# Graph attention by masked counts as the stationary side, with 16-bit tables of weighted projections

**Profiler page.** The page is one execution under the profiler, slowest core; times in us unless marked ns, Lnnn a source line. Parts: engine busy times, 40 slices in busy tenths (PEclk is TensorE's granted clock), DMA queues, the critical chain, the costliest instruction groups (busy, mean ns, idle before and its releaser), DMA issues.

```text
span 1039.1 us, 12880 instructions
## 1 busy us (share of the span) xinstructions
PE 954.8 (92%) x4849; PEld 548.8 (53%) x4849; DVE 604.8 (58%) x1052; ACT 389.9 (38%) x578; POOL 10.4 (1%) x40
## 2 busy tenths in 40 slices
PE   4778999999999999999999998774899999958998
PEld 3556566556655655665566565442344444424565
DVE  6994532262235875443544458877577777776522
ACT  7441511231131114344244334420776677614200
POOL 3000000000000000000000000000000000000000
PEclk9899999999999999999999999987899999988999
DMA  5230032112212230322223110012000000006011
GB/s 195 40 58 16 1 106 51 38 73 50 51 22 82 51 62 1 102 51 42 81 41 51 23 40 1 1 31 82 3 0 1 1 0 1 1 0 112 1 51 51
DMA packets 80038, 43.25 MB, mean 42 GB/s; under 512 B 74720, under 2 KB 74720, under 8 KB 78048
## 3 DMA queue, kind: packets, MB, share of 16 engines
q1 hardware_dynamic: 79968, 42.28, 16.2%
HBM read 21.30 MB, written 2.62 MB: 23 GB/s over the span
## 4 chain that ended last, share of the span: by engine, by line
PE 77%; DVE 18%; ACT 3%; issue 1%; DMA 1%; SPq 0%; DVEq 0%
PE rst L1218 31%; PE agg L1123 29%; PE agg L1266 14%; DVE AH L730 3%; DVE WV L937 2%; DVE HN L727 2%; DVE WV L861 1%; DVE tds L868 1%; PE rst L1290 1%; PE agg L1095 1%; DVE WV L638 1%; DVE HN L680 1%; DVE X L653 1%; DVE HN L850 1%; DVE stat L656 1%
## 5 line engine op out<-in xcount | busy, mean ns | idle before, releaser
L1123 PE MATMUL agg<-AT,HN 125*128 125x417 bf16 (+1 forms) x1680 | 302.3, 341 | 14.5 <-DVE HN L680 13.4
L1123 PEld LDWEIGHTS agg<-AT,HN 125*128 125x128 f16 (+1 forms) x1680 | 163.4, 98 | 149.9 <-DVE HN L680 13.6
L1218 PE MATMUL rst<-WV,HT 128*125 128x512 f16 x840 | 194.1, 381 | 0.0
L1218 PE MATMUL rst<-WV,HN 128*125 128x512 f16 x840 | 192.7, 379 | 0.0
L1266 PE MATMUL agg<-WV,HN 125*65 125x512 f32 (+1 forms) x480 | 176.0, 517 | 6.2 <-DVE WV L937 6.2
L937 DVE SCALAR_TENSOR_TENSOR WV<-WV,fac,AT 125x1250 f32<-125x1250 f32 x80 | 121.0, 1521 | 57.4 <-PE agg L1266 47.9
L1218 PEld LDWEIGHTS rst<-WV,HN 128*125 128x125 f16 x840 | 114.7, 136 | 66.6
L1218 PEld LDWEIGHTS rst<-WV,HT 128*125 128x125 f16 x840 | 115.0, 138 | 65.5 <-issue 1.2
L519 ACT ACTIVATE WV<-HN,fac 125x1250 f32<-125x1250 f32 x80 | 113.9, 1429 | 51.6 <-DVE WV L937 51.6
L1266 PEld LDWEIGHTS agg<-WV,HN 125*65 125x65 f32 x480 | 64.1, 138 | 109.0 <-issue 94.8
L638 DVE SCALAR_TENSOR_TENSOR WV<-rst,unscale,BB 125x512 f32<-125x512 f32 x70 | 52.6, 751 | 115.8 <-PE rst L1218 115.5
(11 more groups left out here) (161 smaller groups left out, 593.1 us busy)
## 6 DMA issues: line engine op xcount, KB each, us to landing
RW<-weights SPq DMA_DIRECT2D x15, 1024.0 KB, 6.8
X<-x SPq DMA_DIRECT2D x5, 512.0 KB, 7.0
out<-X SPq DMA_DIRECT2D x10, 256.0 KB, 2.0
BB<-biases SPq DMA_DIRECT2D x8, 256.0 KB, 3.6
HT<-HN SPq DMA_TRANSPOSE x70, 3.1
HN<-attn SPq DMA_DIRECT2D x2, 256.0 KB, 3.4
WV<-edges SPq DMA_DIRECT2D x1, 313.0 KB, 3.0
abias<-attn_b SPq DMA_DIRECT2D x1, 4.0 KB, 3.5
```

Source lines behind the costliest of these rows:

```text
L1123: ins = nc.tensor.matmul(agg[:, 0, 512 * i:512 * i + hi - lo], HP[0:P, k, w, bass.ds(128 * f, 128)], counts[0:P, k, lo:hi], start=(start a ...
L1218: ins = nc.tensor.matmul(out_ap, sides[s][:, w, k, (128 if s == 0 else P) * m:(128 if s == 0 else P) * m + P], weights16[s][:, v, k, :], s ...
```

**Old kernel.**

- median of three runs: 1041.28 us
- the profiled execution: 1040.96 us, span 1039.1 us
- TensorE matmul busy: 954.8 us (92%), 4,849 instructions
- TensorE weight load busy (overlaps): 548.8 us (53%)
- VectorE busy: 604.8 us (58%)
- ScalarE busy: 389.9 us (38%)
- GpSimd busy: 10.4 us (1%)
- chain that ended last: TensorE 77%, VectorE 18%, ScalarE 3%

**Reference program.**

```python
def _L2_gnn_ref(x, edge_index, Ws, Wb, a_w, a_b):
    v_src, v_tgt = edge_index[0], edge_index[1]
    for h in range(8):
        Wx = x @ Ws[h] + Wb[h]                      # 1250 x 64
        s = Wx[v_tgt] @ a_w[h, :64] + Wx[v_src] @ a_w[h, 64:] + a_b[h]
        s = leaky_relu(s, negative_slope=0.2)
        alpha = segment_softmax(s, v_tgt, n)
        outs.append(segment_sum(alpha[:, None] * Wx[v_src], v_tgt, num_segments=n))
    return stack(outs, axis=1).reshape(n, -1)
```

**Modification.** The attention's sum over edges is split into a flat part and a masked part. Where the score of an edge is above zero the weight is a product of exponentials of the source alone and of the target alone, and else a product of their 0.2-th powers. `table(k)` holds, for every source node and head, two float16 parts of the projections times either source factor (with a denominator column each). The flat part is `AT` (stationary, 128 columns) by the 0.2 table of four heads (260 columns); the masked part uses `mask(h, k)`: ScalarE writes `relu(BIG * (ts + td))` in bfloat16, VectorE takes the minimum with the counts, and the result is the stationary side against both tables of the head (130 columns). The sums come out with nodes on partitions, so that `store_sums` and the transposes back are gone. `add_head` combines them: (flat - masked flat) * ratio + masked.

The scores come from the features times folded weights (`W @ a`, three bfloat16 parts), folded and loaded in stage 2, where the squares of the projection weights are summed by column too. Rows of target scores go through a DRAM tensor and are read back onto all partitions. In stage 6, GpSimd takes the low parts of the first eight tiles and ScalarE the normalisation. After the last head, statistics and features go bank by bank. Stationary sides of layer products are 128 columns wide, not 125.

```diff
-WIDE = 40.0
+WIDE = 12.0
+BIG = 2.0 ** 40
+ALL_BANKS = [(0, 3, 3), (3, 1, 1)]
+BY_BANK = [(0, 1, 3), (1, 1, 3), (2, 1, 3), (3, 1, 1)]
...
+        def mask(h, k):
+            home, i = (HTb, k) if h % 2 == 0 and k < 8 else (RWb, k - 8) if h % 2 == 0 else (AHb, k) if k < 9 else (RWb, 2)
+            return home[:, SLOT * i:SLOT * i + SLOT]
+        def table(k):
+            home, at = (WV, TABLE * k) if k < 7 else (RW, TABLE * (k - 7)) if k < 9 else (HN, 9600)
+            return home[:, at:at + TABLE].bitcast(F16).rearrange("p (w h s n) -> p w h s n", w=2, h=HEADS, s=2)
...
@@ sync @@
                 if e > 1:
                     sp.wait_ge(s_wlo, sum(mats[:e]))
+                if e == 3:
+                    sp.dma_start(raw(0), weights[2 * 6]).then_inc(s_wg, 16)
+                    sp.wait_ge(s_wac, 1)
+                    sp.wait_ge(s_sqg, 1)
                 if e == 8:
-                    sp.wait_ge(s_wx, T)
+                    sp.wait_ge(s_unit, T * HEADS)
...
@@ gpsimd @@
+            for m in range(T - 2):
+                pool.wait_ge(s_hi, T * 6 + m + 1)
+                nc.gpsimd.tensor_tensor(HP[0:P, m, 1, :], Vb[0:P, m % 2, :], HP[0:P, m, 0, :], ALU.subtract).then_inc(s_hp, 1)
...
@@ scalar @@
+            def excess(h, k):
+                act.wait_ge(s_rows[h % 2], 16 * (h // 2 + 1))
+                if h >= 2:
+                    act.wait_ge(s_unit, T * (h - 1))
+                nc.scalar.activation(mask(h, k)[0:P, 0:N], rows[0:P, h % 2, :], ACT.Relu, bias=fac[0:P, 4, k, h:h + 1]).then_inc(s_r, 1)
             def attention():
...
+                for i in range(T):
+                    table_high(T + i)
+                    excess(2 * i // T, 2 * i % T)
+                    excess(2 * i // T, 2 * i % T + 1)
+                    if i in (HALF - 1, T - 1):
+                        load_rows(2 + i // HALF)
+                for h in range(2, HEADS):
                     for k in range(T):
-                        nc.scalar.activation(slots[0:P, j % 4, :], rows[0:P, h % 2, :], ACT.Relu, bias=fac[0:P, 3, k, h:h + 1],
-                                             scale=fac[0:P, 1, k, h:h + 1]).then_inc(s_r, 1)
+                        excess(h, k)
+                    if h + 2 < HEADS:
+                        load_rows(h + 2)
...
@@ vector @@
+            def masked_counts(j):
+                h, k = divmod(j, T)
+                dve.wait_ge(s_r, j + 1)
+                c = mask(h, k)[0:P, 0:N]
+                nc.vector.tensor_tensor(c, c, AT[0:P, k, :], ALU.min).then_inc(s_cm, 1)
+            def add_head(h, group, fl):
+                q, nq, nr = group
+                a, b = 3 * q, 3 * q + nq * nr
+                sums = sums_of(h, q, nq, nr)
+                of = lambda ap: ap.rearrange("p (q r) n -> p q r n", r=nr)
+                sh = of(SH[0:P, a:b, :])
+                dve.wait_ge(s_unit, T * h + b)
+                fl(nc.vector.tensor_tensor(sh, of(WX[0:P, a:b, h, :]), sums[:, :, :, 1, :], ALU.subtract))
+                fl(nc.vector.tensor_tensor(SH[0:P, a:b, :], SH[0:P, a:b, :], fac[0:P, 3, a:b, h].unsqueeze(2).broadcast_to([P, b - a, 65]), ALU.mult))
+                fl(nc.vector.tensor_tensor(sh, sh, sums[:, :, :, 0, :], ALU.add))
+                fl(nc.vector.tensor_scalar(den[0:P, a:b], SH[0:P, a:b, DH], 1e-30, kinv[0:P, h:h + 1], ALU.max, ALU.mult))
+                fl(nc.vector.reciprocal(den[0:P, a:b], den[0:P, a:b]))
+                fl(nc.vector.tensor_tensor(SH[0:P, a:b, 0:DH], SH[0:P, a:b, 0:DH], den[0:P, a:b].unsqueeze(2).broadcast_to([P, b - a, DH]), ALU.mult))
+                to = X[0:P, a:b, DH * h:DH * h + DH]
+                nc.vector.tensor_tensor(to, to, SH[0:P, a:b, 0:DH], ALU.add).then_inc(s_post, b - a)
+                dve.wait_ge(s_post, T * h + b)
+            def edge_weights_masked():
...
+                for t in range(T):
+                    if t + 1 < T:
+                        weighted(T + t + 1)
+                    dve.wait_ge(s_pr, T + t + 1)
+                    table_low(T + t)
+                    masked_counts(2 * t)
+                    masked_counts(2 * t + 1)
+                    dve.wait_ge(s_bt, t + 1)
+                    nc.vector.tensor_copy(WX[0:P, t, :, :].rearrange("p (b h) n -> p b (h n)", b=2), base_of(t)[0:P]).then_inc(s_be, 1)
...
+                for h in range(HEADS - 1):
+                    for group in ALL_BANKS:
+                        add_head(h, group, fl)
+                    if h + 2 < HEADS:
+                        for k in range(T):
+                            masked_counts(T * (h + 2) + k)
+                normalise_sums(lambda group: add_head(HEADS - 1, group, fl))
...
@@ tensor @@
             def sum_neighbours(e):
                 a = averaging(e)
+                if e == 3:
+                    pe.wait_ge(s_cnr, 1)
...
             def attend():
+                pe.wait_ge(s_tab, T)
+                pe.wait_ge(s_fac, 1)
+                for t in range(T):
+                    if t >= 4:
+                        pe.wait_ge(s_be, t - 3)
+                    for k in range(T):
+                        for half in range(2):
+                            for w in range(2):
+                                ins = nc.tensor.matmul(base_of(t)[:, half].rearrange("p (h n) -> p h n", n=65),
+                                                       ATf[0:P, N * k + P * t:N * k + P * t + 128],
+                                                       table(k)[0:P, w, 4 * half:4 * half + 4, 1, :],
+                                                       start=(k == 0 and w == 0), stop=(k == T - 1 and w == 1))
+                    ins.then_inc(s_bt, 1)
+                pe.wait_ge(s_be, T)
                 for h in range(HEADS):
+                    if h >= 2:
+                        pe.wait_ge(s_post, T * (h - 1))
+                    for t in range(T):
+                        for k in range(T):
+                            if t == 0:
+                                if h == 0:
+                                    pe.wait_ge(s_tab, T + k + 1)
+                                pe.wait_ge(s_cm, T * h + k + 1)
+                            for w in range(2):
+                                ins = nc.tensor.matmul(ps[:, 4 * (h % 2) + t // 3, 130 * (t % 3):130 * (t % 3) + 130],
+                                                       mask(h, k)[0:P, P * t:P * t + 128],
+                                                       table(k)[0:P, w, h].rearrange("p s n -> p (s n)"),
+                                                       start=(k == 0 and w == 0), stop=(k == T - 1 and w == 1))
+                        ins.then_inc(s_unit, 1)
```

More of the change, by code:

```diff
@@ L39 @@
 SLOPE = 0.2
-WIDE = 40.0
+WIDE = 12.0
+BIG = 2.0 ** 40
+DEN = 2.0 ** 14
+SLOT = 1256
+TABLE = 1040
+RAW = 2080
 RATIO_MAX = 50.0
@@ L202, in gnn_kernel, with sums_of, base_of @@
         aps = rst[:, :, :].bitcast(BF16)[:, :, 0:5 * 126].rearrange("p s (k n) -> p s k n", k=5)[:, :, :, 0:P]
-        rhop = [rst[:, i, :].rearrange("p (t n) -> p t n", t=4)[:, :, 0:P] for i in range(2)]
+        td_rows_p = ps[:, 2, 0:P]
+        td_dram = nc.dram_tensor("score_rows", (HEADS, N), F32, kind="Internal").ap()
+        def sums_of(h, q, nq, nr):
+            at = 4 * (h % 2) + q
+            return ps[0:P, at:at + nq, 0:130 * nr].rearrange("p q (r s n) -> p q r s n", r=nr, s=2)
+        def base_of(t):
+            return ps[:, 2 * (t % 4):2 * (t % 4) + 2, 0:260]
         nups = [rst[:, 1 - i, 0:65 * 7].rearrange("p (t n) -> p t n", n=65) for i in range(2)]
@@ L295, in gnn_kernel @@
         s_st = sem("output_stored")
-        b_after = [16 * sum(0 if i == 0 else 4 if i == GAT_E else 1 for i in range(e + 1)) for e in STAGES]
+        b_after = [16 * sum(i not in (0, GAT_E) for i in range(e + 1)) for e in STAGES]
         w_after = [16 * sum(0 if i == 0 else 1 if i == GAT_E else 2 for i in range(e + 1)) for e in STAGES]
@@ L333, in _ @@
                     sp.wait_ge(s_hp, T * e)
[L334 to L338, removed]
+                if e != GAT_E:
+                    sp.dma_start(BB[:, :], biases[e - 1:e, :].broadcast_to([128, D])).then_inc(s_b, 16)
+                else:
+                    sp.wait_ge(s_tdc, 1)
+                    sp.dma_start(td_dram.rearrange("h (t n) -> (h t) n", t=T), td_rows[0:T * HEADS, :]).then_inc(s_tdw, 16)
             for m in range(T):
@@ new lines, in rectified @@
+            def rectified(groups):
+                for g, (q, nq, nr) in enumerate(groups):
+                    a, b = 3 * q, 3 * q + nq * nr
+                    act.wait_ge(s_var, g + 1)
+                    nc.scalar.activation(moments[0:P, a:b, 2], moments[0:P, a:b, 1], ACT.Sqrt).then_inc(s_dev, 1)
+                    act.wait_ge(s_shift, T + b)
+                    for m in range(a, b):
+                        if m >= 4:
+                            act.wait_ge(s_hp, T * GAT_E + m - 3)
+                        nc.scalar.activation(VT[0:P, m % 4, :], X[0:P, m, :], ACT.Relu, bias=moments[0:P, m, 3:4],
```

(180 more changed lines are left out.)

315 lines of the change are left out of this document (179 added, 136 removed).

**Effect.** Faster: a run takes 4.2% less time than it did.

The changed kernel takes 997.53 us (median of four runs, 995.87 to 998.98) against 1041.29 us: a ratio of 0.958, 95% interval 0.956 to 0.960. The forecast was 989 us, 970 to 1015. The profiled execution has a span of 995.3 us, 43.8 less than before.

What follows compares the result with a forecast made beforehand. TensorE's fp32 columns were taken to bound the attention, at 2.2 us a pair. From 1041 us, 55 saved (last features at 896 against 951) and 3 given back for column norms make about 989 us, range 970 to 1015.

Steps and rivals of the forecast that it cites:

- the main cause: Attention before: bound by TensorE's fp32 columns, 2.2 us a pair, above ScalarE's 1.43 and VectorE's 1.52.
- The price of a short product: Masked attention products: a 130-column matmul with its 128-column load takes 0.060 to 0.065 us, 12.5 us a head.
- the way to slower: Masked sums: each load-and-matmul pair takes 0.11 us, 176 us in all, time about 1,062 us; chance of slower 0.10.
- Who sets the pace of the later heads: Attention from the third head on: ScalarE's excess rows set the pace at 14.3 us a head.
- The length of the products: Attention: first flat product near 728, flat sums end near 771, two heads near 796, six more near 881.
- the tail: After the last head: statistics and features follow bank by bank and end about 15 us later, 896 against 951.
- what the third layer gives back: Third layer: the wait for column norms gives back about 3 us.
- The start: Ahead of the attention: scores and earlier loads save some 20 us, first tables cost 18; first flat product near 728.

**Why the prediction was right.**

**The direction, and the main cause.** The forecast said that TensorE's fp32 columns bounded the attention, at 2.2 us for each pair of head and source tile (a head took 23.7 us), and that 16-bit products would free it. That is the main cause of the 44 us, and it is shown: the kernel before, with only the type of its two attention operands changed to float16, took 996.4 us, where the whole change took 997.5. There a head fell from 23.7 to 18.7 us, with VectorE's edge weights as the main limit. The change reaches nearly the same time by another sum: it pays 47.4 us for flat sums and then 13.5 us a head. Its products take 151.3 us from first to last, those of the old layout in float16 143.9 us; the whole change wins those 7 us back ahead of the attention. So the swapped sides and the tables bought two-part precision in 16-bit operands at about the price of one part in the old layout; they did not buy more time.

**The price of a short product.** The forecast took 0.060 to 0.065 us for a load of 128 columns with a product of 130, from eight transposes in 0.60 us, and named 0.11 us as the way to slower. Measured were 11.61 us for the first head's 200, 0.058 each, and with both other engines relieved 78.47 us for 1,380, 0.057 each. The Trainium skill's page "TensorE: Matmul & The Clock Gate" (section "Back-to-back issue gap") gives 81 ns for a sustained product of 128 columns with its load; the trace disagrees, and the measurement decides. An estimate by the same section's formula for the isolated gap, N / 2.4 + 2.5 ns with N = 130, is 57 ns, and the trace agrees with that. (The forecast's time for the slower case, 1,062 us, is not what its terms add up to: 176 us in place of 110 for the masked sums gives 1,055.)

**Who sets the pace of the later heads.** The forecast said ScalarE, at 14.3 us a head, with VectorE at 12.5. The name was wrong and the size a little off. VectorE's 7.2 us of minima and 6.3 us of sums come to 13.5 us. ScalarE's ten rows take 12.9 us a head: a row is recorded with 1.33 us where it was 1.43 before, and rows follow each other every 1.24 us, which the forecast, multiplying the recorded length, left out. Halving the minimum gave 4.7 us and put ScalarE on the chain at 12.9 us a head; halving the excess too gave 16.0 us and put TensorE there at 11.4. Leaving out half of the masked products from the third head on gave 1.5 us at most. The three engines lie within 2.1 us a head.

**The length of the products.** The forecast was 728 to 881 us, the trace has 726.9 to 878.2. The slower flat sums (47.4 for 43, since the first 28 products took 5.0 us, at a granted clock of 0.64 after 11.4 us in which TensorE had waited, where later ones take 3.35, and 0.114 us each for 0.108) and the faster heads cancel.

**The mis-sized term: the tail.** The forecast had statistics and features by bank end 15 us after the last product, against 28 before, 13 us saved. None was: the last tile of features is ready 26.0 us after the last product (904.2), against 26.2 before (948.8), and from the last product to the last stage's layer products it is 61.1 us, against 60.5. TensorE does start that stage's neighbour products sooner, 7.7 us after its last product and not 16.0, but then takes 32.3 us for the 120 that took 23.3. VectorE alone makes the last head's sums, statistics, scales and low parts of a bank, 6.4 to 7.8 us a bank, and TensorE's next products of three tiles wait for each: 6.1 us in four waits after the first product, and the first two groups of 18 products ran at a granted clock of 0.56 and 0.67 (5.8 and 5.0 us for 3.4). The forecast named the overlap and didn't add up VectorE's work. VectorE also came to it late, at 873.9 us, because it was still adding the head before, while the first three tiles' products had ended at 870.3. Taking the tail in groups of nine and one instead cost only about 3 us more, so that is all that the order by bank is worth.

**The second: what the third layer gives back.** The forecast was 3 us for TensorE's wait for the column norms. The wait was 2.9 us in the trace, but the products began 3.9 us later than before (the rest is the products that sum the squares), and the first 120 then took 23.3 us for 21.6, at a lowered clock (0.93 in that stretch), so 5.7 us were lost. With the norms in another bank and no wait the kernel took 992.0 us, 5.6 us less, with the clock at 1.00. That clock varies from execution to execution: the profiled one of the kernel with the tail in one group, the same up to there, had the same wait, kept 1.00 and lost nothing behind it.

**The start.** The forecast let savings in the scores (20 us) and the cost of the first tables (18 us) nearly cancel, which gives 2 us, and went on with 6, first product at 728. It is 726.9, in spite of the 5.7 us above: 12.8 us less between the two. The chain shows that a 3.5 us wait for a late bias transfer and the score products and sums of ten tiles on VectorE are gone from it; this part was read, not tested by a run.

**The sum, and the luck in it.** By place the forecast had +3 for the third layer, -6 to the first product, -36 for the products and -13 for the tail, -52 in all. It came out as +5.7 - 12.8 - 37.3 + 0.6 = -43.8 us. The tail and the third layer were 16 us worse than forecast; the start, by 7 us, and the products, by 2, were better. The forecast gave no reason for those 7 us: that it missed by 8 us and not by 16 is luck, though 16 us, about 1,005 us, would have lain in its range too.

**What to carry to other kernels.**

Before restructuring products that bound a stage, price the cheap half of the change by itself: here the operands' type alone, in the old layout and with the low parts left out, gave all of the gain, and the rest of the rewrite has to be judged by its precision, not by its time. When one engine goes from 23 to 11 us of work in a step, read the next two engines at once: VectorE and ScalarE stood at 17.6 and 16.5 us, and every cut below that needs both of them. A tail that is reordered for overlap is still as long as the serial work of the engine that does it, so add up that engine's work per piece before counting on the overlap.

**What the runs showed of the hardware.**

- What a 2.9 us wait of TensorE costs behind it isn't fixed. In the changed kernel's profiled execution the 120 products after it took 23.3 us, at a granted clock of 0.93 (0.58 in the first 2.7 us, so for part of them the lower level, 1.2 GHz, and 1.00 from 293 us on). In the profiled execution with the tail in one group the same wait left the clock at 1.00, and the products took 21.6 us.
- The granted clock also fell where TensorE was off the path: with half of the masked products left out it was 0.75 to 0.83 of full speed in the heads' windows, and a head still took 13.5 us. With float16 operands in the old layout it was 0.72 to 0.81; there 3.9 us a head of the chain lie on TensorE (eight transposes take 1.67 us of it, 0.85 before), so that it may have cost something, which no run separates.
- Stationary sides of 128 columns instead of 125 cut the mean weight load of a layer product from 136 to 98 ns and left the pace as it was: 12 products of 512 columns are 2.59 us apart either way, the loads lying beside the products before them.
- ScalarE's pass over 1,250 columns took 1.33 us with a bfloat16 output and a constant scale, 1.43 us with an fp32 output and a scale read for each partition; which of the two makes the difference wasn't tried.
